# Four transformer layers in one kernel: VectorE's fractions and filter multiply move among its first nine sums, and a TensorE wait moves inside a matrix product

### What does this kernel compute?

```python
def _to_quaternion(x):
    p1 = jnp.diff(x, axis=1, prepend=x[:, :1])
    p2 = jnp.roll(x, 1, axis=2)
    p3 = jnp.cos(x)
    return jnp.stack([x, p1, p2, p3], axis=-1)

def _attention(x, aw, ab, pw, pb):
    qkv = (x @ aw + ab).reshape(B, S, H, 3 * HD)
    q, k, v = jnp.split(qkv, 3, axis=-1)
    qk = _hamilton(_to_quaternion(q), _to_quaternion(k))
    qkv_p = _hamilton(qk, _to_quaternion(v))
    f = jnp.fft.fftn(qkv_p.astype(jnp.complex64), axes=(-3, -2))
    out = jnp.fft.ifftn(f * _spectral_filter(S), axes=(-3, -2)).real
    a = out[..., 0] * (1.0 + 0.1 * _modulation(S))
    return a.reshape(B, S, E) @ pw + pb

def _layer(x, p):
    x = x + _attention(_layernorm(x, ln1w, ln1b), aw, ab, pw, pb)
    h = _layernorm(x, ln2w, ln2b)
    h = jax.nn.gelu(h @ fw + fb, approximate=False) @ mw + mb
    return x + h
```

### What does the change do?

On VectorE the third and fourth fraction stand behind the second and third operation instead of the fourth and sixth, the filter multiply behind the fourth instead of the eighth, and the last two fractions behind the seventh and ninth instead of the tenth and twelfth. On TensorE the second MLP matrix starts when seven of its eight gelu tiles are there, and waits for the eighth ahead of the first product that reads it.

```diff
             def mp(n, b):
                 g = n - 3
                 if b == 0:
-                    after(pe, s["gelu"], FC * (g + 1))
+                    after(pe, s["gelu"], FC * g + FC - 1)
                     after(pe, s["mp_in"], 16 * (g // NC + 1))
...
                 for t in range(2):
                     at = (2 * b + t) * P
                     for f in range(FC):
+                        if b == 0 and t == 0 and f == FC - 1:
+                            after(pe, s["gelu"], FC * (g + 1))
                         mm = pe.matmul(D[b][:, t * E:(t + 1) * E], hid[:, f, at:at + P], mp_w[:, f, :],
...
                 op(2, acc, acc, None, plus, 0)
+                frac(n, 2)
                 op(3, acc, acc, None, minus, 1)
+                frac(n, 3)
                 op(4, tot, acc, tp[:, :, 1:CW + 1], plus)
-                frac(n, 2)
+                filtered(n - 2)
                 op(5, acc, acc, None, plus, 2)
                 op(6, tot, tot, qs, mul)
-                frac(n, 3)
                 op(7, acc, acc, tm[:, :, :], plus)
+                frac(n, 4)
                 op(8, acc, acc, None, plus, 3)
-                filtered(n - 2)
                 op(9, tm[:, :, :], acc, q0, mul)
+                frac(n, 5)
                 if on(g):
                     dve.wait_ge(s["roll_in2"], 48 * n)
                 op(10, acc, k0, v2, mul)
-                frac(n, 4)
                 op(11, tot, tot, tm[:, :, :], minus)
                 op(12, acc, acc, None, plus, 4)
-                frac(n, 5)
                 op(13, acc, acc, None, plus, 5)
                 add(n - 2, 0, "back_pe", "res1")
                 add(n - 2, 1, "back_pe", "res1")
```

### What does the profiler show before the change?

How to read it: one execution, slowest core, us unless ns; L and a number is a source line. 1 busy time by engine, 2 the same in 40 slices (tenths; PEclk the granted TensorE clock), 3 DMA queues, 4 the chain that set the end, 5 groups by cost and what they waited for, 6 DMA issues and landing times. The chain is left out here.

```text
span 2769.5 us, 29472 instructions
## 1 busy us (share of the span) xinstructions
PE 2365.1 (85%) x9260; PEld 1688.8 (61%) x9261; DVE 1683.4 (61%) x2667; ACT 1170.7 (42%) x2005; POOL 1404.3 (51%) x1023
## 2 busy tenths in 40 slices
PE   4568989989989998998998998868998997199997
PEld 3245656656656666656665665767776776066665
DVE  3787787777777777777778778353776442122222
ACT  4455565555555555555555553221001331033332
POOL 2866766765776765775766776150222221511111
PEclk9779999999999999999999999966999997599999
DMA  5211211221211221111121111040001000631110
GB/s 168 65 50 39 69 44 53 69 69 46 69 39 58 69 69 46 54 53 50 54 61 38 38 46 38 0 119 0 1 1 61 1 1 31 226 110 47 49 44 26
DMA packets 106414, 150.42 MB, mean 54 GB/s; under 512 B 30076, under 2 KB 64048, under 8 KB 105520
## 3 DMA queue, kind: packets, MB, share of 16 engines
q1 hardware_dynamic: 99632, 127.80, 15.4%
q0 software_dynamic: 6656, 21.05, 2.1%
HBM read 83.46 MB, written 26.62 MB: 40 GB/s over the span
## 5 line engine op out<-in xcount | busy, mean ns | idle before, releaser
L745 DVE TENSOR_TENSOR double<-double,tu 128x1024 f32<-128x1024 f32 x320 | 393.4, 1229 | 212.1 <-POOL tu L577 197.9
L341 PE MATMUL bank<-xt,at_w 128*128 128x512 f32 x768 | 385.7, 635 | 78.8 <-DVE cosv L671 72.6
L418 PE MATMUL bank<-mp_w,hid 128*128 128x256 f32 x2048 | 452.4, 379 | 0.0
L418 PEld LDWEIGHTS bank<-mp_w,hid 128*128 128x128 f32 x2048 | 388.9, 190 | 53.5
L466 ACT ACTIVATE cosv<-bank,bt 128x512 f32<-128x512 f32 x192 | 131.2, 683 | 472.6 <-PE bank L341 451.9
L341 PEld LDWEIGHTS bank<-xt,at_w 128*128 128x128 f32 x768 | 142.9, 199 | 284.1 <-DVE cosv L671 157.6
L568 POOL TENSOR_SCALAR var_eps<-mv 128x4 f32<-128x4 f32 x72 | 17.2, 239 | 486.7 <-DVE mv L661 484.0
L529 ACT ACTIVATE hid<-bank,fcb 128x512 f32<-128x512 f32 x256 | 176.3, 690 | 146.6 <-PE bank L401 145.5
L399 PE MATMUL bank<-xt_hi,fc_hi 128*128 128x512 f32 x512 | 215.8, 421 | 18.8 <-DVE cosv L671 16.1
L401 PE MATMUL bank<-xt_hi,fc_lo 128*128 128x512 f32 x512 | 201.1, 393 | 0.0
L400 PE MATMUL bank<-xt_lo,fc_hi 128*128 128x512 f32 x512 | 200.9, 392 | 0.0
(11 more groups left out here) (223 smaller groups left out, 5234.8 us busy)
## 6 DMA issues: line engine op xcount, KB each, us to landing
rol<-ring SPq DMA_DIRECT2D x96, 448.0 KB, 3.4
filt<-c_filter SPq DMA_DIRECT2D x32, 512.0 KB, 4.0
order<-c_fill SPq DMA_DIRECT2D x40, 258.0 KB, 3.1
arena<-L_ffn_W SPq DMA_DIRECT2D x8, 1024.0 KB, 6.2
arena<-L_ffn_W POOLq DMA_DIRECT2D x8, 1024.0 KB, 7.7
rol<-ring SPq DMA_DIRECT2D x192, 32.0 KB, 3.0
rows<-order SPq DMA_DIRECT2D x40, 130.0 KB, 2.1
rows<-order SPq DMA_DIRECT2D x40, 128.0 KB, 2.2
```

Of the source, the lines that this page charges most:

```text
L341: mm = pe.matmul(C[i % 2], at_w[:, k, j, P * e:P * e + P], xt1[:, k, :], start=(k == 0), stop=(k == EH - 1))
L418: mm = pe.matmul(D[b][:, t * E:(t + 1) * E], hid[:, f, at:at + P], mp_w[:, f, :], start=False, stop=(t == 1 and f == FC - 1))
L745: V.tensor_tensor(o, i0, i1, f).then_inc(s["ham_step"], 1)
```

### How fast was the old version?

| | |
|---|---|
| time, median of 3 | 2767.3 us (2767.22 to 2776.55) |
| profiled execution | 2771.24 us, span 2769.5 us |
| TensorE busy | 2365.1 us, 85% |
| VectorE busy | 1683.4 us, 61% |
| GpSimd busy | 1404.3 us, 51% |
| ScalarE busy | 1170.7 us, 42% |
| granted TensorE clock, mean | 0.934 |
| granted TensorE clock, 240 to 1300 us | 0.99 |

### Did it help?

Faster: a run takes 1.8% less time than it did.

The changed kernel takes 2720.2 us (2718.4 to 2721.2) against 2767.3 us for the kernel before: ratio 0.9819, 95% interval 0.9801 to 0.9837. It is faster, by 47 us where 77 were forecast, and 2720.2 lies above the range.

A forecast was written before the change was run, and what follows sets the result against it. It took TensorE, mostly waiting for others, to bound the four layers; 2.1 us at the transposes plus 0.78 us for the gelu made 2.8 a step, counted as 29 x 2.7 = 78 us less about 1: 2690 us, range 2672 to 2716.

The forecast's parts named there:

- 77 were forecast: Whole kernel: 29 full steps at 2.7 us gain 78 us, less about 1 us for layer borders, giving 2690 us.
- what VectorE's new order frees: TensorE's last QKV products, back projection and half the first MLP matrix come earlier; about 2.1 us a step remains.
- some 3.4 us earlier: TensorE finishes the work from its last QKV products through half the first MLP matrix 3.4 us sooner, without standing.
- a gain of 2.1 us a step: At the transposes, which need both first residual additions: they can move by only about 2.1 us; TensorE waits the rest.
- three to five sums: On VectorE, the third and fourth fractions and the filter multiply move ahead of three to five sums of 1.2 us each.
- the last gelu's 0.78 us: Second MLP matrix on TensorE: the last gelu is needed seven products later, so its whole 0.78 us wait goes each step.
- GpSimd's slack: VectorE's last addition waited 3.09 us for the second MLP matrix; 2.8 us about uses this up, perhaps losing a few tenths.
- 2.7 us at the layer borders too: All 29 full steps were credited 2.7 us each, with only about 1 us in total taken off for layer borders.
- that VectorE meets nobody sooner: The 2690 us forecast counted no VectorE standing for the heads product or ScalarE's rounding; that was left to the slower case.
- The rival of the forecast: VectorE stands 3.5 us a step for the heads product or ScalarE's rounding, delaying additions: 2788 us; slower given chance 0.02.

### Why the forecast had the side right and the size wrong

A step is the time of one block of 512 tokens in the pipeline, 51.33 us in the kernel before and 49.05 in the changed one, by the median of the 25 ordinary steps.

**Right: what VectorE's new order frees.** The forecast let TensorE run some 3.4 us earlier and be stopped at the transposes, which need residual additions behind the same sums, for a gain of 2.1 us a step. TensorE's wait for the filter multiply fell from 51.8 to 2.9 us between 240 and 1900 us, and 27 waits of 1.4 us for the additions took its place. Where VectorE's first sum of the block read one operand from PSUM and so didn't disturb, the order alone was worth 1.98 us a step (50.03 against 48.05 us). The forecast said that the moved instructions pass three to five sums; by the diff the third fraction passes two, the fourth three and the filter multiply four. Its 3.4 us do not hang on that count.

**Wrong, and the main cause: that the last gelu's 0.78 us "goes in full".** TensorE's wait did go, and the time didn't. With the gelu edit alone on the kernel before, the kernel took 2766.9 us, ratio 0.9989, the step stayed at 51.35 us, and TensorE's waits for fractions ahead of QKV matrices grew from 44.8 to 74.2 us; with the gelu wait put back in the changed kernel it took 2722.2 us against 2720.2. The time went into VectorE's first sum of each block, 128x1024 elements. It reads two operands in SBUF, and GpSimd's products of the same size read SBUF too; the sum, issued in the middle of a product, ends only 1.1 us after that product's end, and the next product takes 3.35 us instead of 2.36. Coming earlier, the sum only grew, from 1.64 to 2.76 us with the gelu edit alone and to 2.41 us with both edits. What shows it: with the sum reading PSUM in place of one of the SBUF operands, which leaves out a term of the result, at the same place and size, it took 1.22 us, the product beside it 2.36, the step fell from 49.05 to 48.05 us and the kernel from 2720.2 to 2682.3 us. This agrees with the Trainium skill, SBUF — State Buffer, section "Who interferes with whom": a VectorE instruction with two SBUF inputs contends with a GpSimd instruction that reads SBUF, and the shared port goes to one of them as an exclusive lock.

**So the terms don't add.** The first sum ends 1.1 us behind the end of a product, and the products start from the statistics behind the residual additions, so that chain closes the step: from the additions' end through GpSimd to the end of the product, 26.7 us, 1.1 us for the sum, and 21.2 us for the rest of VectorE's list up to the additions, 49.05 in all. From the statistics to that product GpSimd shows no wait in the trace, and from the sum to the additions VectorE shows none. The kernel before stood in the same chain one product later, with 29.0 us in place of 26.7. VectorE's order brought the sum across one product's end, worth about 2.3 us (51.33 to 49.05), more than its own 2.0; the gelu edit crossed none and brought nothing. The forecast weighed GpSimd's slack only at the last addition of the step (3.09 us, now 0.43), and it never looked at the length of the first sum, which was 1.64 us where its neighbours were 1.23.

**Wrong: 2.7 us at the layer borders too.** The forecast's 29 steps hold the three at which a new layer begins, and it took only about 1 us off for them. The distance of first sums across a border grew, from 60.25, 60.75 and 60.29 us to 61.28, 62.16 and 61.39. Most of that growth is only that the sum ahead of the border is issued earlier and ends no earlier: from the end of one sum to the end of the next, the borders grew by 0.3, 0.7 and 0.3 us. But they gained nothing. The load of the next layer's first MLP weights stands on SyncE's queue behind nine copies, the first of which was issued at 581.4 us, when a product of GpSimd ended, and the load followed at 588.8 us. The first copy was issued 14.0 us behind the residual additions in both kernels, so this chain moved no more than they did. ScalarE splits these weights ahead of its first QKV banks and waited 14.58 us for them at the first border (12.60 before), and VectorE's first sum stands behind ScalarE's work there. With the load put ahead of the copies the border intervals fell to 57.0 to 57.3 us and the kernel to 2706.8 us.

SyncE's first copy and ScalarE's split at the first border, in the kernel before:

```profile
589.05 0.69 SPq L231 DMA_DIRECT2D rol<-ring  x1
...
603.32 2.19 ACT L498 ACTIVATE fc_hi<-fc_whole,ln 128x1024 fp32r<-128x1024 f32 x2 [12.60 <-DMA ln<-L_attn_ln_b]
```

and in the changed kernel, with the load:

```profile
581.36 0.69 SPq L231 DMA_DIRECT2D rol<-ring  x1
...
588.83 0.58 SPq L181 DMA_DIRECT2D fc_whole<-L_attn_fc_w  x1
...
595.60 2.19 ACT L500 ACTIVATE fc_hi<-fc_whole,ln 128x1024 fp32r<-128x1024 f32 x2 [14.58 <-DMA ln<-L_attn_ln_b]
```

TensorE waited for the same load, for 3.85 us at the first border instead of 0.81. Its granted clock was 0.50 behind that wait, 1.2 GHz, and the 32 small products took 6.88 us instead of 3.73; at the other two borders they took 7.0 and 6.7 us behind waits of 4.27 and 4.14, where the kernel before had 6.0 and 5.0 behind waits of about 1.0. With the early load they took 3.63 us at a clock of 1.00. Little of this reached the step: VectorE waited 0.25 us for the small products at the first border. That TensorE's clock is lower after idle time is also what the Trainium skill says, TensorE: Matmul & The Clock Gate, Part 1.

**Wrong in small: that VectorE meets nobody sooner.** The rival of the forecast, in which VectorE stands for ScalarE's rounding, did come about, but in the first two steps alone, which lack the MLP's work on VectorE. There the early fourth fraction waited 3.0 us; each of these steps grew by 3.0 to 3.4 us, and the next fell by 2.0, so that the fourth first sum came at 246.3 us instead of 242.1. VectorE's timeline in the changed kernel:

```profile
93.67 0.69 DVE L673 SCALAR_TENSOR_TENSOR cosv<-bank,cosv 128x512 f32<-128x512 f32 x1 [3.02 <-ACT bank L472]
```

Added up between the fourth and the last first sum, the 25 ordinary intervals brought 53.9 us and the borders took back 3.5; the start took 4.2. The 77 us forecast had 67.5 for the 25 and about 7 for the borders. So of the 30 us missing nearly 14 lie in the ordinary steps, nearly 11 at the borders and 4 in the start. The two profiled spans differ by 50.9 us; the 4.7 us that are left lie behind the last first sum. Of these 3.7 are gained in the last steps of the layers, where no first sum follows: the kernel before has three more waits of 0.78 us for a gelu there and the changed one none. There the gelu edit does seem to pay. The last 1 us lies behind the layers, in code that is the same in both.

### What carries over to other kernels?

Before adding up waits that an edit removes, look for an instruction that is longer than its neighbours of the same shape: here a sum of 1.64 us among sums of 1.23 stood between the edit and its gain, and what came earlier by less than a product was swallowed. If such an instruction shares a port with another engine's stream, time comes in lengths of that stream's instructions; look for a form with an operand in PSUM (here run only with a term of the result left out) or a place where the other engine is idle. Holding the other engine back can cost more: with the product held back until the sum was done, the kernel took 2738.4 us against 2720.2. Price the irregular steps (borders, start) on their own, as what holds them may be a queue that the edit doesn't move.

### What did the runs show of the hardware?

- VectorE's 128x1024 float32 sum with two SBUF inputs, issued 0.1 to 2.3 us ahead of the end of a GpSimd product, ended 1.1 us behind that end, so it took 1.22 to 3.4 us by where it was issued, and once 5.04 us, behind two products. With GpSimd waiting or with one input in PSUM it took 1.22 us. Sums with one input in PSUM ran at 1.22 us beside products all along. The collision cost GpSimd 1 us too (3.35 against 2.36).
- The other way round, it was GpSimd that was longer. Its scaling of 128x4 means, 0.19 us elsewhere in the step, took 1.18 us when it began 0.10 us into a VectorE sum with two SBUF inputs; the two ended within 0.1 us of each other. VectorE and GpSimd in the changed kernel:

```profile
931.00 1.23 DVE L747 TENSOR_TENSOR double<-ring,cosv 128x1024 f32<-128x1024 f32 x1
...
924.43 0.19 POOL L571 TENSOR_SCALAR minus_mean<-mv 128x4 f32<-128x4 f32 x1
...
931.10 1.18 POOL L571 TENSOR_SCALAR minus_mean<-mv 128x4 f32<-128x4 f32 x1
```

- TensorE's granted clock fell to 0.50 behind waits of only 1.16 and 1.98 us in the run with the held back product, in two steps of three, and such a step took 50.7 us; with the same waits and the clock at 1.00 it took 49.1. Behind the single wait of 1.42 us in the changed kernel it stayed at 1.00.
- At the first border TensorE's wait grew by 3.0 us, and the 32 small products behind it by 3.2 us, at a clock of 0.50 instead of 1.00. VectorE's first sum behind them came only some 0.3 us later by it, as ScalarE's wait for the same load held the step too.
